# Loading one expert's output bias per pass, reordering the last output products, and sharing the last normalisation between three engines

## What was changed

In layer 0 the bias `b2` of all experts was broadcast to 128 partitions in one load ahead of the loop, and VectorE and ScalarE waited for it with three smaller loads. Now each pass loads its own expert's row of it, and the first bias has a semaphore of its own, awaited by ScalarE just before the loop. In both layers the output products of the last two blocks run for the first tile of rows first and then for the second, and VectorE goes on as soon as the first tile is complete; GpSimd stores each tile as soon as that tile is ready. In the last stage ScalarE normalises, VectorE multiplies by gamma, and GpSimd adds the residual for six of the eight sequences.

```diff
-        b2 = None if gated else k.sb(c, L + "b2", [128, E, D])
+        b2 = None if gated else k.sb(c, L + "b2", [128, D])
...
                     sp.dma_start(gam[:], a["gam0"]).then_inc(c_in, 16)
                     sp.dma_start(bet[:], a["bet0"]).then_inc(c_in, 16)
-                    sp.dma_start(b1[:], a["b1"]).then_inc(c_in, 16)
-                    sp.dma_start(b2[:].rearrange("p e d -> p (e d)"),
-                                 a["b2"].rearrange("e d -> (e d)").partition_broadcast(128)).then_inc(c_in, 16)
+                    sp.dma_start(b1[:], a["b1"]).then_inc(b1_in, 16)
                 else:
                     sp.dma_start(lb[:], a["bet1"].partition_broadcast(T)).then_inc(lb_in, 16)
                 n = sp.value_load(last, min_val=LEAST, max_val=PASSES)
                 with sp.Fori(0, n) as j:
                     e = expert(j)
                     load(j, e, [(g, i) for g in range(1, FG) for i in range(CH) if (g, i) not in LATE])
+                    if not gated:
+                        sp.wait_ge(y_b, j * 2 + 1)
+                        sp.dma_start(b2[:], a["b2"][bass.ds(e, 1), :].broadcast_to([128, D])).then_inc(b2_in, 16)
                     rows(j + 1)
...
-                    if gated:
-                        pool.wait_ge(y_v, j + 2)
-                        pool.wait_ge(y_a, j + 2)
-                    else:
-                        pool.wait_ge(y_b, j + 1)
                     for s in range(2):
+                        if not gated:
+                            pool.wait_ge(y_b, j * 2 + s + 2)
+                        elif s == 0:
+                            pool.wait_ge(y_v, j + 2)
+                        else:
+                            pool.wait_ge(y_a, j + 2)
                         if s == 1:
...
+                def second(q, s):
+                    wh, wl = hi[q // 4 % 2][OUT], lo[q // 4 % 2][OUT]
+                    cut = slice(128 * s, 128 * s + 128)
+                    for t, (h, w) in enumerate(((hh, wh), (hh, wl), (hl, wh))):
+                        mm = nc.tensor.matmul(ps[:, 4 + s, :], h[q % 4][:, cut], w[:, q % 4, :],
+                                              start=q == 0 and t == 0, stop=q == NB - 1 and t == 2)
+                    return mm
+
                 turn(0)
...
-                    for kb in range(NB + LAG):
+                    for kb in range(NB + LAG - 2):
...
-                        if kb >= LAG:
+                        if LAG <= kb < NB + LAG - 2:
                             q = kb - LAG
...
                             pe.wait_ge(h_done, NB * j + q + 4 + 1)
-                            wh, wl = hi[q // 4 % 2][OUT], lo[q // 4 % 2][OUT]
                             for s in range(2):
-                                cut = slice(128 * s, 128 * s + 128)
-                                for t, (h, w) in enumerate(((hh, wh), (hh, wl), (hl, wh))):
-                                    mm = nc.tensor.matmul(ps[:, 4 + s, :], h[q % 4][:, cut], w[:, q % 4, :],
-                                                          start=q == 0 and t == 0, stop=q == NB - 1 and t == 2)
+                                mm = second(q, s)
                             mm.then_inc(out_done, 1)
+                    for s in range(2):
+                        for q in range(NB - 2, NB):
+                            if s == 0:
+                                pe.wait_ge(h_done, NB * j + q + 4 + 1)
+                            mm = second(q, s)
+                            if s == 1:
+                                mm.then_inc(out_done, 1)
+                        if s == 0:
+                            mm.then_inc(out_half, 1)
...
-                    dve.wait_ge(c_in, 64)
+                    dve.sem_inc(y_b, 1)
+                    dve.wait_ge(c_in, 32)
...
-                    dve.wait_ge(out_done, NB * j + USED + NB)
+                    dve.wait_ge(out_half, j + 1)
                     dve.wait_ge(y_free, j + 1)
                     dve.wait_ge(label_v, j + 1)
                     nc.vector.tensor_tensor(dest[:], label[:, :, 0], dump[:], ALU.max)
                     nc.vector.tensor_scalar(y[:, 0, :], ps[:, 4, :], label[:, 0, 1:2], None, ALU.mult).then_inc(y_v, 1)
                     dve.wait_ge(y_v, j + 2)
                     if not gated:
+                        dve.wait_ge(b2_in, j * 16 + 16)
                         for s in range(2):
                             if s == 1:
                                 dve.wait_ge(y_a, j + 2)
-                            ins = nc.vector.scalar_tensor_tensor(
-                                out=y[:, s, :], in0=b2[:, bass.ds(e, 1), :].rearrange("p e d -> p (e d)"),
-                                scalar=label[:, s, 1:2], in1=y[:, s, :], op0=ALU.mult, op1=ALU.add)
-                        ins.then_inc(y_b, 1)
-                        dve.wait_ge(y_b, j + 1)
+                            nc.vector.scalar_tensor_tensor(out=y[:, s, :], in0=b2[:], scalar=label[:, s, 1:2],
+                                                           in1=y[:, s, :], op0=ALU.mult, op1=ALU.add).then_inc(y_b, 1)
+                        dve.wait_ge(y_b, j * 2 + 3)
                     labelled(j + 1)
...
-                    act.wait_ge(c_in, 64)
+                    act.wait_ge(c_in, 32)
...
+                if not gated:
+                    act.wait_ge(b1_in, 16)
...
+                def add(b):
+                    pool.wait_ge(us, b + 1)
+                    pool.tensor_tensor(k.x[:, b, :], k.x[:, b, :], u[b % 3][:], ALU.add).then_inc(fin, 1)
+
                 for b in range(B):
                     pool.wait_ge(va, b + 1)
                     pool.tensor_tensor(rs[:, b:b + 1], rs[:, b:b + 1], k.nhalf[:, 0:1], ALU.pow).then_inc(ri, 1)
+                    if 2 <= b < LAST + 2:
+                        add(b - 2)
 
             @block.vector
             def _(dve):
                 own = Steps(dve, own_v)
 
-                def out(b):
+                def shift(b):
                     dve.wait_ge(ri, b + 1)
-                    dve.wait_ge(zs, b + 1)
-                    nc.vector.scalar_tensor_tensor(out=k.x[:, b, :], in0=z[:, b, :], scalar=rs[:, b:b + 1],
-                                                   in1=k.x[:, b, :], op0=ALU.mult, op1=ALU.add).then_inc(fin, 1)
+                    nc.vector.scalar_tensor_tensor(out=nm[:, b:b + 1], in0=mv[:, b, 0:1], scalar=-1.0, in1=rs[:, b:b + 1],
+                                                   op0=ALU.mult, op1=ALU.mult).then_inc(ng, 1)
+
+                def scale(b):
+                    dve.wait_ge(un, b + 1)
+                    nc.vector.tensor_tensor(u[b % 3][:], u[b % 3][:], lg[:], ALU.mult).then_inc(us, 1)
 
                 for b in range(B):
                     dve.wait_ge(z_in[b], 16)
                     own.link(nc.vector.bn_stats(k.st[:, b, :], z[:, b, :]))
                     own.link(nc.vector.bn_aggr(mv[:, b, :], k.st[:, b, :]))
                     nc.vector.tensor_scalar(rs[:, b:b + 1], mv[:, b, 1:2], EPS, None, ALU.add).then_inc(va, 1)
-                    if b == 0:
+                    if b >= 1:
+                        shift(b - 1)
+                    if b == 2:
                         dve.wait_ge(g_in, 16)
-                    nc.vector.scalar_tensor_tensor(out=z[:, b, :], in0=z[:, b, :], scalar=mv[:, b, 0:1], in1=lg[:],
-                                                   op0=ALU.subtract, op1=ALU.mult).then_inc(zs, 1)
-                    if b >= 1:
-                        out(b - 1)
-                out(B - 1)
+                    if b >= 2:
+                        scale(b - 2)
+                shift(B - 1)
+                for b in range(LAST, B):
+                    scale(b)
+                    dve.wait_ge(us, b + 1)
+                    if b == LAST:
+                        dve.wait_ge(fin, LAST)
+                    nc.vector.tensor_tensor(k.x[:, b, :], k.x[:, b, :], u[b % 3][:], ALU.add).then_inc(fin, 1)
+
+            @block.scalar
+            def _(act):
+                for b in range(B):
+                    act.wait_ge(ng, b + 1)
+                    if b >= 3:
+                        act.wait_ge(fin, b - 2)
+                    nc.scalar.activation(u[b % 3][:], z[:, b, :], ACT.Identity, bias=nm[:, b:b + 1],
+                                         scale=rs[:, b:b + 1]).then_inc(un, 1)
 
 
 class Attention1:
```

More of the change, by code:

```diff
@@ L979, in experts @@
         y_b, label_v, label_a, made = (k.sem(L + n) for n in ("y_bias", "label_dve", "label_act", "dump_made"))
+        b1_in, b2_in, out_half = k.sem(L + "b1_in"), k.sem(L + "b2_in"), k.sem(L + "out_half")
         lb_in, own_v, issue = k.sem(L + "lb_in"), k.sem(L + "dve_own"), k.sem(L + "store_issue")
@@ L1181, in _ @@
                 with dve.Fori(0, n) as j:
-                    e = 0 if gated else dve.value_load(k.table[0:1, bass.ds(j, 1)], min_val=0, max_val=E - 1)
                     for kb in range(NB):
@@ L1300, in finish @@
         rs = k.sb(c, "f_rs", [T, B])
+        nm = k.sb(c, "f_nm", [T, B])
```

(4 more changed lines are left out.)

## The computation

```python
# layer 0: 8 experts, inner width 2048
h = jax.nn.gelu(jnp.einsum('td,efd->tef', xf, W1) + b1, approximate=False)
y = jnp.einsum('tef,edf->ted', h, W2) + b2
x = x + jnp.einsum('ted,te->td', y, w)
...
# layer 1: 8 experts, inner width 1024
y = jnp.einsum('ebsf,edf->bsed', jax.nn.silu(gate) * up, w_down)
out = jnp.sum(rw[..., None] * jnp.take_along_axis(y, top_idx[..., None], axis=2), axis=2)
mu = jnp.mean(out, axis=-1, keepdims=True)
var = jnp.mean(jnp.square(out - mu), axis=-1, keepdims=True)
x = x + (out - mu) * jax.lax.rsqrt(var + 1e-5) * ln_gamma + ln_beta
```

## Baseline

| | |
|---|---|
| time, median of 3 | 1786.88 us |
| the profiled execution, its own time | 1784.43 us |
| its span | 1782.7 us |
| TensorE busy | 1596.6 us (90%) |
| VectorE busy | 1087.8 us (61%) |
| ScalarE busy | 780.5 us (44%) |
| GpSimd busy | 177.2 us (10%) |
| first products of layer 0's experts | 227.40 us |
| its last store's issue, and the next stage's first load | 606.56 and 613.85 us |
| layer 1's last output product, and its two stores' issues | 1740.86, 1742.92 and 1748.54 us |
| last stage, its VectorE work begins and ends | 1758.77 and 1779.12 us |
| last stage, one sequence on VectorE | 2.33 us |

### Its profile

One profiled execution on the slowest core, in us unless ns is written; L12 is line 12 of the kernel. 1 busy time (PEld: TensorE's weight loads), 2 busy tenths in 40 slices (PEclk: granted clock), 3 DMA queues, 4 the chain that ended last, 5 costly groups with the idle time before them and its releaser, 6 DMA issues. The chain is left out here.

```text
span 1782.7 us, 31768 instructions
## 1 busy us (share of the span) xinstructions
PE 1596.6 (90%) x11904; PEld 1371.2 (77%) x11904; DVE 1087.8 (61%) x2044; ACT 780.5 (44%) x1410; POOL 177.2 (10%) x166
## 2 busy tenths in 40 slices
PE   6998389999999489899999999999999749999990
PEld 5786289999999389588787787878787549999990
DVE  3687567777777543156565565656565547767774
ACT  2445155555555332145454444544453324445540
POOL 1113201111111110200000000000000030011002
PEclk9998599999999789999999999999999869999995
DMA  6995366666666344241110112020112046666643
GB/s 188 366 399 200 116 224 206 210 202 201 209 212 210 110 145 151 72 126 35 31 53 23 49 27 58 18 58 22 54 25 86 11 136 211 209 203 195 218 161 90
DMA packets 92117, 246.00 MB, mean 138 GB/s; under 512 B 32758, under 2 KB 39414, under 8 KB 76790
## 3 DMA queue, kind: packets, MB, share of 16 engines
q1 hardware_dynamic: 81526, 219.87, 36.5%
q0 software_dynamic: 10496, 24.81, 5.9%
HBM read 179.14 MB, written 65.50 MB: 137 GB/s over the span
## 5 line engine op out<-in xcount | busy, mean ns | idle before, releaser
L1804 PE MATMUL banks<-a_ch,a_wm 128*128 128x362 f32 (+1 forms) x1024 | 285.5, 340 | 9.5 <-DVE a_cl L1965 9.5
L1155 DVE TENSOR_TENSOR e_lo<-e_raw,e_hi 128x2048 fp32r<-128x2048 f32 x98 | 225.3, 2299 | 87.1 <-ACT e_hi L1235 87.1
L1112 PE MATMUL banks<-e_xh,e_hi 128*128 128x256 f32 x768 | 215.9, 281 | 10.5 <-DVE e_xl L1171 10.5
L1112 PE MATMUL banks<-e_xl,e_hi 128*128 128x256 f32 x768 | 215.7, 281 | 0.0
L1112 PE MATMUL banks<-e_xh,e_lo 128*128 128x256 f32 x768 | 215.3, 280 | 0.0
L1235 ACT CAST e_hi<-e_raw 128x2048 fp32r<-128x2048 f32 x98 | 186.5, 1903 | 29.0 <-PE banks L1129 29.0
L1804 PEld LDWEIGHTS banks<-a_ch,a_wm 128*128 128x128 f32 x1024 | 186.1, 190 | 11.1 <-DVE a_cl L1965 10.6
L1804 PE MATMUL banks<-a_cl,a_wm 128*128 128x362 f32 (+1 forms) x512 | 168.8, 330 | 0.0
L1978 DVE TENSOR_REDUCE a_nmax<-banks 100x1 f32<-100x822 f32 x128 | 123.5, 1007 | 71.9 <-PE banks L1838 71.9
L1112 PEld LDWEIGHTS banks<-e_xh,e_hi 128*128 128x128 f32 x768 | 145.1, 189 | 16.9 <-issue 10.9
L1129 PE MATMUL banks<-e_hi,e_hh 128*128 128x512 f32 x384 | 153.6, 400 | 0.0
(11 more groups left out here) (268 smaller groups left out, 3036.6 us busy)
## 6 DMA issues: line engine op xcount, KB each, us to landing
e_raw<-wout SPq DMA_DIRECT2D x50, 1024.0 KB, 14.7
e_raw<-w SPq DMA_DIRECT2D x34, 1024.0 KB, 19.7
slot_rows<-a_zero SPq DMA_DIRECT2D x66, 514.0 KB, 9.8
e_raw<-wgate SPq DMA_DIRECT2D x17, 1024.0 KB
e_raw<-wup SPq DMA_DIRECT2D x17, 1024.0 KB, 5.1
a_craw<-ctxT SPq DMA_DIRECT2D x32, 361.0 KB
e_xs<-slot_rows SPq DMA_DIRECT2D x18, 514.0 KB, 3.7
p_raw<-Wkv SPq DMA_DIRECT2D x4, 1024.0 KB, 12.4
```

What stands on the lines that cost most here:

```text
L1112: mm = nc.tensor.matmul(ps[:, bank, 0:CAP], w[:, cc, cut], x[:, cc, :], start=t == 0, stop=t == len(terms) - 1)
L1155: nc.vector.tensor_tensor(lo[g % 2][i], raw[q % RAW][:], hi[g % 2][i].bitcast(F32), ALU.subtract)\
L1804: mm = nc.tensor.matmul(ps[:, 6 + half, 0:wide], w[:, cc, cut], x[:, cc, start:start + wide], start=cc == 0 and t == 0, stop=cc == DC - 1 ...
```

## Forecast, written ahead of the run

The path that sets the end, where TensorE or the chain behind it has no slack, was taken as the bound: -6.0 + 4.2 - 2.0 + 1.0 = -2.8 us, from 1786.88 to about 1784 us, range 1778 to 1789.

## On the chip

About level: a run takes 0.44% less time than it did.

The changed kernel takes 1777.87 us (median of 7, 1776.60 to 1778.87) against 1785.61 us (median of 7, 1781.91 to 1788.09): a ratio of 0.9956, with a 95% interval of 0.9945 to 0.9968. The forecast was counted from 1786.88 us, the median of three runs; over seven the kernel before takes 1785.61, which is 1.3 of the 6 us between the forecast and the time.

A forecast was written before the change was run, and what follows sets the result against it.

The forecast's parts named there:

- the earlier start of the first expert stage: Start of the first expert stage: without the wait on the second bias, transposes and TensorE start earlier, -6.0 us.
- the pair of terms for layer 0's passes and the end of that stage: First expert stage: reordered product stalls about 0.6 us a pass, +4.2 us for seven passes; stage end gains 0.6 us.
- Layer 1's end: End of the second expert stage: first rows complete 1.4 us sooner and, with the input early enough, all 1.4 is gained.
- The last stage: Last stage: GpSimd sets the pace at 2.2 to 2.6 us against 2.33; end moves -1 to +3, counted +1 us.
- The strongest way to end slower: Last stage: GpSimd's additions collide with VectorE, 2.3 us each, costing 6 us more; stall 0.8 us a pass; 1791 us.

## Looking back

### Why the prediction was wrong

The main cause of the measured outcome is the earlier start of the first expert stage. With the bias loads changed alone the kernel took 1778.04 us against 1784.56, and the stage's first product came 7.55 us after the stage's start instead of 13.81: 6.26 us. The forecast had 6.0 for this, from the wait for the 2.1 MB broadcast and the transposes that end next. That step held.

The step that failed is the pair of terms for layer 0's passes and the end of that stage. The forecast said +4.2 us for a stall in seven passes, on the ground that TensorE is busy throughout and nothing absorbs it, and a stage end shorter by only 0.6, since VectorE's other work and the stall would leave no more. Together that is a loss of 3.6 us; measured is +2.30 for eight passes and -3.08 for the stage's end, a gain of 0.78. These 4.4 us are nearly the whole distance between -2.8 and -7.7; the unchanged stretches give 0.5 in the profiles. The forecast was also counted from 1786.88 us, where the kernel before has a median of 1785.61.

- The stall is there, and by the mechanism forecast: with the last block's products drawn ahead, TensorE needs the low part before VectorE has made it, and waits once in each pass. With the old order put back into the changed kernel the wait was gone, and passes two to eight took 45.70 us each instead of 46.19. So its size was 0.49 us a pass and not 0.6. The forecast added a release and a weight load of 0.3 us to a shortfall of 0.3; the trace shows the load and the product starting 0.05 us after the low part's end.
- Another stall went away, for which the forecast had no term. TensorE was not busy throughout: in every pass but the first it waited for the low part of the pass's first block, which ended 5.91 us after the last product of the pass before, with the product at 5.96. Released early, VectorE ends it at 5.00 in the changed kernel, and the product starts at 5.83; with the slow step behind it that is 0.23 us a pass. The kernel with the new order, the early signal and the stores tile by tile, but the old bias loads, has 5.00 and 5.84, so the bias loads are not needed for it. The two stalls add up to 8 x 0.49 - 7 x 0.23 = 2.3 us, as measured.
- The stage end was mis-sized by more than the passes. From the last output product to the second store's issue it takes 7.39 us instead of 10.65. The first tile's earlier end gives 1.47 of this: the whole lead of its products came through, where the forecast left 0.6 of 1.4. Another 0.68 is the bias of the second tile, for which the first store no longer waits; the kernel with only the stores tile by tile has that, and a shorter store's instruction, with 8.44 us in all. And 1.19 is the length of the store's instruction on GpSimd, which the forecast took for given: before, it started 0.65 us into VectorE's next split and took 3.07 us; now it starts 0.58 us ahead of the split and 0.30 us into VectorE's addition of the second tile's bias, which is shorter, and takes 1.88. (The second store follows 0.08 us later than before.) With the split held back the 3.07 became 1.55.

Layer 1's end was forecast at -1.4 and measured at -1.39: there the last low part is ready in time and no split stands beside the store. The last stage was forecast at +1 and measured at +1.21, and at +1.10 in the kernel that changes this stage alone; GpSimd sets the pace, with a period of 2.26 us where 2.2 to 2.6 were forecast.

The strongest way to end slower, colliding additions of 2.3 us each, did not come about: the addition takes 1.26 us. It is VectorE's shift, an operation on 100 numbers, that waits for it: 0.73 us instead of 0.15. The Trainium skill, SBUF — State Buffer, section "SBUF: two separate sides", says that a VectorE operation with two inputs in SBUF and a GpSimd operation that reads SBUF share one pair of ports, held by whichever starts first until its instruction has ended. The shift that ends 0.01 us after the addition agrees with it, and so does the store's instruction that ends 1.43 us after the split. In the other direction the store does not hold the split up, and there the trace differs from that rule: where the store's instruction starts 0.01 us ahead and takes 1.55 us, the split starts and takes 2.31 us, against 2.29 in the other cases.

### What to carry to other kernels

A semaphore that counted several loads released its waiters here only when the largest, of 2.1 MB, had landed: give a small load that starts the work its own, and move the large one to where it is used. Before products are reordered so that one result is ready early, check when the input of those moved ahead is made; here half the lead (three products instead of six), with the old order kept, had no stall at all, and that kernel took 1775.34 us, against 1777.87 (the intervals of their ratios overlap, but its passes are 3.67 us shorter and its stage ends 1.01 us longer). Look also for short waits that the engine already has before calling it busy throughout: one of 0.23 us a pass gave back 1.6 us here. Where a chain on GpSimd follows work on VectorE, look at what VectorE does next: here a start 0.68 us earlier saved 2.2 us.

### What the runs showed of the hardware

The length of GpSimd's indirect store instruction goes with VectorE's operation beside it. It takes 1.55 us with none beside it, and 1.55 to 1.56 when it starts 0.01 us ahead of a split of 128 x 2048 numbers. It takes 3.75 us when it starts 0.05 us into the split, and 3.06 to 3.07 when it starts 0.65 us into it: whenever it starts inside the split it ends 1.43 to 1.51 us after it. Started 0.30 us into a bias addition of 128 x 512, it takes 1.88 us and ends 1.43 us after that. So which of the two starts first, by a few hundredths of a microsecond, makes 2.2 us (3.75 against 1.55). The split itself takes 2.29 to 2.31 us either way. In the other direction a VectorE operation on 100 numbers took 0.73 us while GpSimd added two tiles of 100 x 512, against 0.15. TensorE starts on a low part 0.05 us after VectorE's operation is drawn to end (588.66 to 588.71).
